# The convolution's output stored chunk by chunk, with the GLU's weight rows in a matching order

**Profiler page.** One profiled execution on the slowest core, in us unless ns is written; L12 is line 12 of the kernel. 1 busy time (PEld: TensorE's weight loads), 2 busy tenths in 40 slices (PEclk: granted clock), 3 DMA queues, 4 the chain that ended last, 5 costly groups with the idle time before them and its releaser, 6 DMA issues. The chain is left out here.

```text
span 1985.9 us, 29166 instructions; the slowest of 8 cores (1956.0 to 1985.9 us)
## 1 busy us (share of the span) xinstructions
PE 1651.0 (83%) x9595; PEld 1254.8 (63%) x9595; DVE 1320.8 (67%) x3211; ACT 957.2 (48%) x2012; POOL 675.2 (34%) x920
## 2 busy tenths in 40 slices
PE   4996667735888899957999999999999995287887
PEld 3775455523555555546888888888888774166765
DVE  4887876199658570056666666666666673889995
ACT  5997677526878776652333333333333321132212
POOL 1325445145324240004433333333333442123213
PEclk9998788967778655568999999999999998587988
DMA  3225555545879888779444444444444310789991
GB/s 86 72 73 112 120 125 128 141 93 118 206 192 216 201 195 178 173 208 220 149 127 128 128 127 128 128 128 128 128 128 122 106 54 18 251 293 310 311 328 64
DMA packets 261846, 304.63 MB, mean 153 GB/s; under 512 B 18808, under 2 KB 179832, under 8 KB 261696
## 3 DMA queue, kind: packets, MB, share of 16 engines
q1 hardware_dynamic: 223472, 282.13, 51.9%
q10 hardware_dynamic: 37072, 18.28, 3.2%
q0 software_dynamic: 1152, 2.36, 0.5%
HBM read 266.53 MB, written 103.28 MB: 186 GB/s over the span
## 5 line engine op out<-in xcount | busy, mean ns | idle before, releaser
L1365 POOL TENSOR_TENSOR rstdc<-varc,minus_half 128x1 f32<-128x1 f32 x192 | 153.0, 797 | 528.7 <-DVE varc L1229 528.7
L859 ACT ACTIVATE carry<-states 32x126 f32<-32x126 f32 x512 | 213.2, 416 | 49.4 <-POOL states L960 42.2
L69 PE MATMUL zp<-g_hi,gw_hi 128*128 128x512 f32 x512 | 211.5, 413 | 23.1 <-DVE gw_lo L1328 20.6
L781 PE MATMUL yp<-pg_out,carry 128*128 128x128 f32 x512 | 174.7, 437 | 57.8 <-ACT carry L859 57.8
L69 PE MATMUL zp<-g_lo,gw_hi 128*128 128x512 f32 x512 | 207.2, 405 | 0.0
L69 PE MATMUL zp<-g_hi,gw_lo 128*128 128x512 f32 x512 | 207.1, 405 | 0.0
L781 PEld LDWEIGHTS yp<-pg_out,carry 128*128 128x128 f32 x512 | 109.2, 266 | 127.6 <-issue 67.9
L1709 DVE SCALAR_TENSOR_TENSOR mixed<-expert,gate,mixed 128x1024 f32<-128x1024 f32 x112 | 166.1, 1483 | 10.2 <-DMA expert<-tw_d 3.3
L1174 ACT ACTIVATE hp<-hp,gate_bias 128x512 f32<-128x512 f32 x64 | 42.5, 664 | 264.4 <-PE hp L69 264.4
L776 PE MATMUL yp<-taps,u 128*64 128x128 f32 x1024 | 154.2, 394 | 0.0
L1150 ACT ACTIVATE work<-zp,half_bias 128x512 f32<-128x512 f32 x64 | 44.2, 690 | 205.9 <-PE zp L69 205.9
(11 more groups left out here) (242 smaller groups left out, 4450.0 us busy)
## 6 DMA issues: line engine op xcount, KB each, us to landing
expert<-tw_d SPq DMA_DIRECT2D x128, 512.0 KB, 5.9
taps<-kernel_d SPq DMA_DIRECT2D x128, 256.0 KB, 5.4
tw_d<-in_TW1T SPq DMA_DIRECT2D x64, 512.0 KB, 6.4
tw_d<-in_TW2T SPq DMA_DIRECT2D x64, 512.0 KB, 7.6
x_t<-in_x_rev SPq DMA_DIRECT2D x64, 256.0 KB, 3.1
pg_in<-powers_d SPq DMA_DIRECT2D x128, 128.0 KB, 4.3
pg_out<-powers_d SPq DMA_DIRECT2D x128, 128.0 KB, 4.1
y_d<-y_s ACTq DMA_DIRECT2D x64, 256.0 KB, 5.1
```

What stands on the lines that cost most here:

```text
L69: done = nc.tensor.matmul(out_, a, b, start=(first and k == 0 and m == 0), stop=(last and k == pairs - 1 and m == 2))
L781: last = nc.tensor.matmul(yp[:, n % YR, j, pair], carry[:, n % CR, j, pair], pg_out[:, r, pair], start=False, stop=True, skip_group_check= ...
L859: last = nc.scalar.activation(carry[to:to + N, n % CR, :, q // 2, q % 2, 1:CH], states[N * q:N * q + N, b % XR, 1:CH, m, g:g + PAIR].rearr ...
L1365: nc.gpsimd.tensor_tensor(rstdc[:, which, i], varc[:, which, i], s.minus_half[:, :], ALU.pow).then_inc(root[which], 1)
```

**Old kernel.**

| | us |
|---|---|
| median of 3 runs | 1982.91 (1981.95 to 1993.25) |
| the profiled execution's time | 1987.66 |
| its span on the slowest core (core 7) | 1985.9 |
| TensorE busy | 1651.0 (83%) |
| VectorE busy | 1320.8 (67%) |
| ScalarE busy | 957.2 (48%) |
| GpSimd busy | 675.2 (34%) |

**Computes.**

```
u   = (layernorm(x) @ in_W.T + in_b).T                # 512 channels x 8192 tokens
k   = 2 * real(sum_n Ceff * exp(dtA * t))             # one long filter for each channel
y   = gelu(causal_convolution(u, k) + u * D_skip)
z   = glu_W @ y + glu_b                               # 1024 rows: a and g
a,g = split(z)
s   = (a * sigmoid(g)).T @ out_W.T + out_b + layernorm(x)
x   = x + layernorm(s)
x   = x + layernorm(ffn(layernorm(x)))                # weights mixed from 8 experts by a gate
```

**Change tried.**

`y_d` was channels x tokens and becomes chunks x channels x tokens of a chunk. A save writes, for each chunk and each half of the array, four channels side by side (2 KB). The channels of a pair of groups then stand in the order 0, 2, 4, 6, 1, 3, 5, 7, and `glu_WT`'s rows are copied into that order by two DMAs inside DRAM, issued on SyncE's queue after the loads of x's chunks 8 and 12. The GLU reads its `y` tile as four pieces of 512 bytes in each partition, and its weights from the copy.

```diff
+                def lay_out_glu(h):
+                    sp.dma_start(glu_w_d.rearrange("(n h r) c -> h n r c", h=2, r=4)[int(h)],
+                                 glu_WT.rearrange("(n r h) c -> h n r c", h=2, r=4)[int(h)]).then_inc(glu_laid, 16)
...
                 for s in range(CH):
                     load(s)
+                    if s in (8, 12):
+                        lay_out_glu(s == 12)
...
                     channels = PAIR * Q
-                    to = s.y[n * channels:(n + 1) * channels, :].rearrange("(k h) (c p) -> k (h c) p", h=2, p=P)
-                    act.dma_start(to.rearrange("k r p -> r k p"), y_s[:, n % YS].rearrange("r j i p -> r (j i) p")
+                    to = s.y[:, n * channels:(n + 1) * channels, :].rearrange("c (h r) p -> h c (r p)", h=2)
+                    act.dma_start(to, y_s[:, n % YS].rearrange("r j i p -> r (j i p)")
                                   ).then_inc(y_saved[n % YS], 16)
...
-                    sp.dma_start(y_t[:, n % YR], s.y[k * P:(k + 1) * P, b * BT:(b + 1) * BT]).then_inc(y_loaded[n % YR], 16)
+                    sp.dma_start(y_t[:, n % YR].rearrange("p (c t) -> p c t", c=TB),
+                                 s.y[b * TB:(b + 1) * TB, k * P:(k + 1) * P, :].rearrange("c p t -> p c t")
+                                 ).then_inc(y_loaded[n % YR], 16)
...
                 for n in range(KD):
                     load_y(n)
+                sp.wait_ge(s.glu_laid, 32)
                 for k in range(KD):
-                    sp.dma_start(glu_stage[:, k], glu_WT[k * P:(k + 1) * P, :]).then_inc(glu_w_loaded[k], 16)
+                    sp.dma_start(glu_stage[:, k], s.glu_w[k * P:(k + 1) * P, :]).then_inc(glu_w_loaded[k], 16)
...
-    s.y = scratch("y_d", (D, L))
+    s.y = scratch("y_d", (CH, D, P))
+    s.glu_w = scratch("glu_w_d", (D, 2 * D))
```

More of the change, by code:

```diff
@@ L71, in three_pass, with project_and_powers @@
     return done
-def project_and_powers(nc, s, x_rev, in_WT, in_b, log_dt, C_re, C_im, log_A_real, A_imag, D_skip, u,
+def project_and_powers(nc, s, x_rev, glu_WT, in_WT, in_b, log_dt, C_re, C_im, log_A_real, A_imag, D_skip, u,
                        scan_same, scan_cross, scale_same, scale_cross, tap_weights, skip):
     ident, minus_half, powers_d = s.ident, s.minus_half, s.powers
+    glu_w_d, glu_laid = s.glu_w, s.glu_laid
     with ExitStack() as ctx:
@@ L961, in _, with glu_and_gate @@
                                                 ALU.subtract).then_inc(scaled, 1)
-def glu_and_gate(nc, s, x, glu_WT, glu_b, out_WT, out_b, gate_w1T, gate_b1, TW1T, TW2T, own_mask, own_x1, gate_sum):
+def glu_and_gate(nc, s, x, glu_b, out_WT, out_b, gate_w1T, gate_b1, TW1T, TW2T, own_mask, own_x1, gate_sum):
     with ExitStack() as ctx:
@@ L1808, in s4d_glu_and_gated_ffn @@
         s.fin_saved = sem("fin_saved")
+        s.glu_laid = sem("glu_laid")
         s.relaid = sem("relaid")
@@ L1816, in s4d_glu_and_gated_ffn @@
             skip = sb("skip", [P, G // QUADS])
-            project_and_powers(nc, s, x_rev, in_WT, in_b, log_dt, C_re, C_im, log_A_real, A_imag, D_skip, u,
+            project_and_powers(nc, s, x_rev, glu_WT, in_WT, in_b, log_dt, C_re, C_im, log_A_real, A_imag, D_skip, u,
                                scan_same, scan_cross, scale_same, scale_cross, tap_weights, skip)
@@ L1822, in s4d_glu_and_gated_ffn @@
         gate_sum = sb("gate_sum", [P, KD, NBLK])
-        glu_and_gate(nc, s, x, glu_WT, glu_b, out_WT, out_b, gate_w1T, gate_b1, TW1T, TW2T, own_mask, own_x1, gate_sum)
+        glu_and_gate(nc, s, x, glu_b, out_WT, out_b, gate_w1T, gate_b1, TW1T, TW2T, own_mask, own_x1, gate_sum)
         mixed_ffn(nc, s, gate_w2T, gate_b2, W1T, b1, W2T, b2, TW1T, Tb1T, TW2T, Tb2, own_x1, gate_sum, out)
```

**Predicted.** It took the convolution as bound jointly by TensorE and DMA engines until 660 us, then by TensorE at its low clock. Terms of -4 + 1 + 1.5, about -1.5 us, gave 1981 us, range 1966 to 1996 us.

**Outcome.** Slower: a run takes 6.5% more time than it did.

The changed kernel took 2113.03 us (median of 4 runs, 2104.69 to 2114.88) beside 1988.08 us of the kernel before; the ratio is 1.0655, 95% interval 1.0618 to 1.0692. It is 6.5% slower, and the range of 1966 to 1996 us did not hold it. (Comparisons leave out runs in which one die was disturbed by a lower clock; single such runs lie in some of the medians given.)

The account below looks back on a forecast made before the run.

Parts of the forecast that it names:

- Longer packets save a quarter of the saves' DMA time, of which 4 us reach the end: Convolution saves: 2 KB packets save perhaps a quarter of 64 us, half where TensorE has idle time; 4 us counted.
- From 660 us TensorE at its low clock sets the pace, so the saves hardly matter there: Convolution from 660 us: clock 0.54 then 0.50, TensorE busy 92 and 94%; cheaper packets buy almost nothing.
- The DMA engines stand at 0.86 to 0.87, taken as how full they are: Convolution, 470 to 660 us: bound jointly, TensorE busy 166 of 190 us with DMA engines at 0.86 to 0.87.
- The copy of the GLU weights costs 1 us: Early copies inside DRAM: 12.8 us per 1 MB, x loads behind late by about 0.6 us, twice; plus 1 us.
- Short reads delay the GLU's start by 1 to 2 us and stay hidden later: GLU: first four loads in 512-byte packets delay its start 1 to 2 us; later 8.2 us loads, six deep, stay hidden.
- The strongest way to lose: the x loads held up and every GLU block a microsecond late, 2025 us: x loads held for each copy's full length, GLU blocks a microsecond late: 26 + 16 us; slower by over 1%: 0.10.
- the expected 4 us: Convolution saves: the gain counted from longer packets where TensorE has idle time before 660 us.

**Why the prediction was wrong.**

The main cause of the measured 6.5% is that each save of the convolution's output, written as 2 halves x 64 chunks x 2 KB, ran on two DMA engines in place of sixteen. With the layout, packets and addresses kept and only each save cut into two DMAs of 64 rows, the kernel took 1983.5 us, 1.0038 of before; with 4 KB of unused space that makes those rows 2 x 32, it took 2112.8 us.

- *Longer packets save a quarter of the saves' DMA time, of which 4 us reach the end.* This is the step that failed. The quarter came out nearly right: 512 bytes took 27.5 ns and 2 KB 84.6 ns, 23% less per byte, and the queue's share fell from 3.2 to 2.5% of all engines' time. That was luck, as the two figures it was drawn from (27 ns for 493 bytes, 74 ns for 1262) are nearly equal per byte and give no quarter. And the sum spread that time over 16 engines, which was true of the old save (16 completions) and not of the new one (3, with at most two packets in flight for 99% of the time). On two engines the saves are 346 us, with their part of the loads an estimated 518 us, against about 370 us for which the stage had lasted. The saves' stretch grew by 120.9 us (mean of the cores).
- *From 660 us TensorE at its low clock sets the pace, so the saves hardly matter there.* True of cheaper saves, not of a transfer that fills two engines: the stretch became bound by loads and saves, with TensorE busy for 368 of 491 us, and for 67 of 90 us between 760 and 850 us, where at the same clock of 0.50 it had been busy for 85.
- *The DMA engines stand at 0.86 to 0.87, taken as how full they are.* After the change the mean over the saves' stretch fell from 0.83 to 0.62 while the loads' landings doubled (taps 5.4 to 11.1 us). A mean over 16 engines does not show two that are full.
- *The copy of the GLU weights costs 1 us.* It was under-sized: the first save came 5.3 us later, and nearly as late (5.4 us) in the run with the cut saves. On the slowest cores ScalarE's wait for x between 40 and 110 us grew from 0.6 to 4.3 us, around the copies issued at 43 and 61 us. The sum had taken 12.8 us for a copy, which landed after 8.8 us, and steps of 5.1 us between x's loads, the mean of the whole stage; where the copies run the steps were 3.7 us before, which leaves a late load less time. Whether that makes up the 5.3 us was not tried.
- *Short reads delay the GLU's start by 1 to 2 us and stay hidden later.* With the saves cut in two the start was 2.0 us later (22.7 in place of 20.7 us), and the wait of the GLU's first step for `y` was 19.2 us in all in place of 27.3 on the slowest cores: right. In the changed kernel the gap grew by 7.1 us, since SyncE's first read came 9.0 us after the last save's issue, before 2.8 us.
- *The strongest way to lose: the x loads held up and every GLU block a microsecond late, 2025 us.* It named the wrong places. The time was lost at the save, whose shape stood in the diff.
- *Even spread over all engines the new form was not faster:* with the saves cut in two the kernel took 1983.5 us beside 1977.2, and its saves' stretch 374.0 us beside 369.6 (means of the cores). ScalarE then issues 128 DMAs at a median of 0.50 us in place of 64 at 0.37; whether that eats the expected 4 us was not tried.
- The GLU's matmuls took 12.5 us less after the change, and 11.1 us less with the cut saves. The granted clock there was 0.99 in the trace after and 0.94 on the slowest core before, but 0.99 also on another core before, so it is no gain that the change is shown to bring; why the clock differs stays open.

**What to carry to other kernels.**

Read a DMA's two sides as the instruction carries them: the outermost dimension that is left after merging decided here how many engines share the transfer (sixteen at 128 or 64, four at 4, two at 2), and a rearrangement that put a 2 in front of 64 turned sixteen engines into two. Price a transfer by the load on the engines that it uses, its bytes there plus their part of all other traffic, and not by the mean share. Where unrelated loads land later while the mean DMA share falls, count the completions of each DMA first.

**What the runs showed of the hardware.**

- A DMA's semaphore tells its spread: 16 updates for 128 or 64 rows outermost, 5 for 4, 3 for 2.
- So do its packets in flight at once, though the trace names no packet's engine: up to 22 for saves on sixteen engines, at most four for 96% of the time on four, at most two for 99% on two. While two saves were on their way together (246 us of one trace) there were still no more than two for all but 0.8 us, so the two engines are the same from save to save.
- A few full DMA engines slow everything that is spread over all of them: loads of 256 KB landed after 5.3 us with saves on sixteen engines, 6.7 on four, 11.2 on two.
- Moving rows from 256 to 260 KB apart changed the time from 2113.0 to 2101.5 us (one run) and a 2 KB packet's from 84.6 to 85.3 ns, little beside the loss of 130 us. The Trainium skill, page "DMA: Bandwidth & Descriptors", section "Latency and other measured facts", reports that copies between DRAM tensors run slower where rows lie a large power of two apart, at 164 GB/s for 2 MiB beside 207 for 512 KiB; no run here has such steps.
